# One load of the residual input, issued by GpSimd in place of SyncE, in an 8-core attention and FFN kernel

### Which function is being tuned?

```python
h = _layernorm(x) * (1 + ca) + sa
x = x + ga * attn(h)        # softmax(q (h Wk^T Wa^T)^T) (h Wv^T Wb^T)
h = _layernorm(x) * (1 + cb) + sb
x = x + gb * ffn(h)         # fake-quantized W_fc, exact gelu, fake-quantized W_proj, plus LoRA
# x: (4, 4096, 1024) f32; W_fc (4096, 1024), W_proj (1024, 4096)
# sa, ca, ga, sb, cb, gb = silu(c) @ wmod, one set per batch element
# fake quantization: w/scale is rounded, clipped and scaled again, scale = max|w| / 127
```

### Which lines change?

The load of 128 rows of x into `x_st0`, once per block of the attention stage, is issued from GpSimd's stream and not from SyncE's. Its place in the emission order, its wait and its semaphore are as before.

```diff
@@ in _emit_pv, part 0
             tB, evB = emit_trans(1, ic, s.alphaB, st["expB"], "s")
             st["transB_done"] = tB
             st["evB"] = evB
-            st["xd"] = em("sync", lambda e, ic=ic: e.dma_start(
+            st["xd"] = em("gpsimd", lambda e, ic=ic: e.dma_start(
                 out=s.x_st0[:], in_=s.x_in[ic * 128:(ic + 1) * 128, :]),
                 waits=[("v", st["x0"])], inc="d_xr")
```

### Where does the old version spend its time?

How to read it: one execution, slowest core, us unless ns; L and a number is a source line. 1 busy time by engine, 2 the same in 40 slices (tenths; PEclk the granted TensorE clock), 3 DMA queues, 4 the chain that set the end, 5 groups by cost and what they waited for, 6 DMA issues and landing times.

```text
span 2838.9 us, 24618 instructions; the slowest of 8 cores (2811.9 to 2838.9 us)
## 1 busy us (share of the span) xinstructions
PE 1708.3 (60%) x7994; PEld 759.9 (27%) x7994; DVE 996.0 (35%) x1745; ACT 756.1 (27%) x1290; POOL 456.8 (16%) x621
## 2 busy tenths in 40 slices
PE   4530403246565666576667567656617959779598
PEld 1110202122222322233333233333302323323233
DVE  3423333344444553445545554555310020210201
ACT  2320101132222221434443443344213132031230
POOL 0002222213333110222222222232100000000000
PEclk9865656567777787677788788878758979979799
DMA  4524233232222221112221322232152113221130
GB/s 140 173 54 130 85 122 112 89 97 69 67 71 71 67 71 38 56 63 89 86 75 67 100 78 71 69 101 74 55 180 82 52 60 89 74 68 54 60 101 30
DMA packets 90839, 233.37 MB, mean 82 GB/s; under 512 B 23860, under 2 KB 23989, under 8 KB 90696
## 3 DMA queue, kind: packets, MB, share of 16 engines
q1 hardware_dynamic: 55224, 126.77, 15.0%
q0 software_dynamic: 35488, 105.03, 11.2%
HBM read 193.85 MB, written 37.88 MB: 82 GB/s over the span
## 4 chain that ended last, share of the span: by engine, by line
PE 41%; DMA 19%; DVE 16%; issue 10%; ACT 9%; POOL 2%; SPq 1%; DVEq 1%; ACTq 0%; POOLq 0%
PE pE L1417 8%; PE pO L1459 8%; DMA amst<-wpj_in 5%; PE pO L1211 5%; PE pE L1113 5%; PE pE L1138 4%; DMA amst<-wfc_in 4%; ACT h_stage L742 3%; DMA wm<-wmod_in 3%; PE pE L755 2%; DVE amx L634 2%; ACT h L1381 2%; POOL q_sc L812 2%; PE pE L1425 1%; DMA wpjq_sc<-qbf 1%
## 5 line engine op out<-in xcount | busy, mean ns | idle before, releaser
L1417 PE MATMUL pE<-h,wfcst 128*128 128x512 bf16 x1024 | 244.8, 382 | 3.7 <-DVE lora L1397 3.7
L1459 PE MATMUL pO<-wpj_sb,hid 128*128 128x512 bf16 x1024 | 226.4, 379 | 15.8 <-DVE outb L1475 12.1
L949 POOL TENSOR_TENSOR qt<-qt,qkf 128x1024 f32<-128x1024 f32 x64 | 149.8, 2341 | 242.3 <-ACT qkf L943 242.3
L634 DVE TENSOR_REDUCE amx<-amst 128x1 f32<-128x256 f32 x256 | 106.6, 417 | 178.6 <-DMA amst<-wpj_in 102.9
L1211 PE MATMUL pO<-u_tm,alphaT 128*128 128x512 bf16 x512 | 145.7, 455 | 15.1 <-DVE alphaT L1090 15.1
L1113 PE MATMUL pE<-ak_fm,q_stg 128*128 128x512 bf16 x512 | 146.9, 458 | 0.5 <-DMA q_stg<-q_sc 0.5
L755 PE MATMUL pE<-h_stage,wkaT 128*128 128x512 bf16 x512 | 128.1, 417 | 30.0 <-ACT h_stage L742 30.0
L631 POOL DMA_DIRECT2D amst<-wfc_in x128 | 68.7, 537 | 452.9 <-DVE amx L639 324.7
L733 PE MATMUL pT<-idb,xnb 128*128 128x128 bf16 x256 | 32.4, 306 | 175.2 <-DVE xnb L721 175.2
L1432 ACT ACTIVATE hid<-pE,bfc_col 128x512 bf16<-128x512 f32 x128 | 88.0, 687 | 176.3 <-PE pE L1425 176.2
L1459 PEld LDWEIGHTS pO<-wpj_sb,hid 128*128 128x128 bf16 x1024 | 97.7, 98 | 137.9 <-issue 24.5
(11 more groups left out here) (190 smaller groups left out, 2612.1 us busy)
## 6 DMA issues: line engine op xcount, KB each, us to landing
wfcst<-wfcq_sc SPq DMA_DIRECT2D x128, 256.0 KB, 2.5
wm<-wmod_in SPq DMA_DIRECT2D x32, 768.0 KB, 4.3
x_st<-x_in SPq DMA_DIRECT2D x48, 512.0 KB, 3.9
amst<-wfc_in POOLq DMA_DIRECT2D x128, 128.0 KB, 2.6
amst<-wpj_in POOLq DMA_DIRECT2D x128, 128.0 KB, 2.6
wst<-wfc_in POOLq DMA_DIRECT2D x32, 512.0 KB, 3.6
wst<-wpj_in POOLq DMA_DIRECT2D x32, 512.0 KB, 4.4
wfcq_sc<-qbf POOLq DMA_DIRECT2D x32, 256.0 KB, 2.3
```

The costliest lines, as they stand in the source:

```text
L634: t_r = em("vector", lambda e, c0=c0, c1=c1, first=first, p=p: e.tensor_reduce(out=s.amx[:, (c0 if first else c1):(c0 if first else c1) + ...
L949: t_dd = em("gpsimd", lambda e, qt=qt, qkf=qkf: e.tensor_tensor(out=qt[:], in0=qt[:], in1=qkf[:], op=OP.subtract), waits=[("s", t_kf)], in ...
L1417: t_mm = em("tensor", lambda e, ic=ic, oc=oc, p=p, sl=sl: e.matmul(out=s.pE[:, sl * 512:(sl + 1) * 512], lhsT=wfcst[p][:, ic * 128:(ic + 1 ...
L1459: t_mm = em("tensor", lambda e, tt=tt, vc=vc, hc=hc: e.matmul(out=s.pO[:, vc * 512:(vc + 1) * 512], lhsT=hid[:, hc * 512 + tt * 128:hc * 5 ...
```

### How fast was the old version?

| | |
|---|---|
| time before, median of 2 runs | 2882.91 us (2848.18 and 2917.64) |
| profiled execution, its own time | 2840.47 us |
| its span, slowest core (core 7) | 2838.9 us |
| spans of the 8 cores | 2811.9 to 2838.9 us |
| mean granted TensorE clock of the cores | 0.781 to 0.791 |
| busy: PE / DVE / ACT / POOL | 60% / 35% / 27% / 16% of the span |
| attention stage | about 1128 to 2080 us of the span |
| software DMA queue (q0) | 105.03 MB, 11.2% of 16 engines |
| median from issue to landing: store of a W_fc tile (256 KB) / load of x (512 KB) | 2.3 us / 3.9 us |
| hardware DMA queue (q1) | 126.77 MB, 15.0% of 16 engines |

### Faster or slower?

The kernel needs nearly the same time, 0.35% less.

| | before | after |
|---|---|---|
| median of all timed runs | 2845.10 us (41 runs) | 2833.35 us (42 runs) |
| ratio after / before | | 0.9965, 95% interval 0.9948 to 0.9982 |
| profiled execution: its time, its span | 2840.47, 2838.9 us | 2833.62, 2832.1 us |
| block 0 to block 15 of attention, mean of 8 cores | 823.6 us | 811.8 us |
| the same, fastest and slowest core | 813.4 and 835.3 us | 808.8 and 819.5 us |

The kernel is 0.35% faster, about 10 us. The row on the blocks of attention is the time from the start of the first-half exponential (L1126) in block 0 to its start in block 15, read from the trace of each core. The mean falls by 11.8 us, so the stage holds the gain. In each kernel the trace is of one execution.

A forecast was written before the change was run, and what follows sets the result against it. In the attention stage TensorE waits once per block for the weight quantization chain, through a tile store's landing and ScalarE's L991. Winning 11 + 4, about 15 us of 2848, with part perhaps lost to a lower clock, gave 2837 us, range 2810 to 2878.

The forecast's parts named there:

- its sum: Attention stage: 11 us from ScalarE's first-half waits before L991 plus 4 us from second-half ones, about 15 us of 2848, 0.5%.
- The direction, the place and the path: Faster, by less of ScalarE's wait before L991, as the x load moves behind the next tile's store, about 20 us later.
- a lower clock: TensorE: part of the about 15 us gain may come back as a lower clock; no size given.
- The extra 16 issues on GpSimd: GpSimd, one issue more per block: 16 x 0.55 us = 8.8 us, paid in idle time.
- The q load and the x1 store still share the engines: Block end: both still share the engines with the tile store, so only part of ScalarE's waits before L991 is won.
- two thirds: ScalarE before L991, first half of the blocks: about two thirds of 16.0 us over 8 waits is won, 11 us.
- this limit: Second half of the blocks: VectorE is ready hardly sooner, so only a quarter of 17.9 us is won, 4 us.
- The strongest other side: GpSimd's software queue: x load delays tile stores and weight loads about 1 us per block; x1 store keeps landing long; 2864 us.

### Why was the prediction right, and where its sum was right by luck?

**The main cause.** At each block end the load of x, the load of the next q, the store of a quantized tile and the store of the sum left within 1.6 us of each other (the trace has them at 1565.43, 1565.85, 1566.40 and 1566.96 us), and ScalarE's last quantization step, in whose stream the attention work also stands, waited for that tile's store. With the x load (and with it the q load) out of this group, these waits fell from 31.9 to 6.9 us per core, and the 15 blocks from 823.6 to 811.8 us. With the x load alone moved later, still issued by SyncE, they took 812.5 us, and with the q load alone let go 814.3 us: the loads at the block end are the cause, and taking one of them away is enough for most of the gain. How it costs time is shown for half of the gain. A kernel that left all transfers where they were and only gave the tiles a sixth buffer, so that ScalarE need not wait, got 813.9 us. Two cores before the change and two after it lost about 10 us more in their first blocks, and none with the sixth buffer; without these cores the three kernels took 820.6, 809.3 and 813.9 us. So without the wait 6.6 of 11.3 us are won, all but about 0.6 of them as shorter gaps of TensorE (the stage's time less its matmuls; the sums stand below). The change shortened the gaps by about as much, 5.4 us; its other 5.9 us are matmuls that ran at a higher clock, and why they did is open.

Why a store in one queue lands late behind a load in another is told by the trace only as a size: that store took 5.23 us, the median of its group 2.3. The Trainium skill, page "DMA: Bandwidth & Descriptors", section "Queues, rings and completion order", says that the increment of a DMA's semaphore lands only after every earlier write of the same DMA engine, across its queues. By that the store waits for the data of the x and q loads, whichever queue they are in. The traces agree that the queue doesn't matter, for the waits fell to 7.3 us with both loads moved and left in SyncE's queue, and to 6.9 us with the x load in GpSimd's. Whether the store's data or only its semaphore came late, no run tells apart.

**The direction, the place and the path: right.** The prediction put the gain at ScalarE's wait in front of L991, by 15 us of 2848, and gave 2837 us and not 2833, since part might come back as a lower clock; that is a ratio of 0.9961. Measured were 2833 us and a ratio of 0.9965, about 10 us of 2845. The extra 16 issues on GpSimd were to cost 8.8 us of its idle time: its busy time rose by 9.9 us, and the stage got shorter. The x load lands 3.9 us after its issue as before, and nobody waits for it.

**"The q load and the x1 store still share the engines": wrong for q.** The q load left too, without being touched, because SyncE's program is in order and it had stood behind the x load's wait. With the q load alone let go the waits fell from 31.9 to 18.3 us; with the x load alone moved, to 9.9 us. The wait on the first half's stores did not fall by two thirds but wholly, 16.0 us to none on the slowest cores.

**The size: waiting was counted as time.** The sum took what goes from the wait as won. Row for row, on core 0 in one block, before the change:

```profile
1499.00 1.15 ACT L962 ACTIVATE qt<-qt,kcol 128x1024 f32<-128x1024 f32 x1
1502.47 1.15 ACT L991 ACTIVATE qbf<-qkf,kcol 128x1024 bf16<-128x1024 f32 x1 [2.32 <-DMA wfcq_sc<-qbf]
1503.71 0.63 ACT L943 ACTIVATE qkf<-qki 128x512 f32<-128x512 int32 x1
```

and after it:

```profile
1499.71 1.15 ACT L962 ACTIVATE qt<-qt,kcol 128x1024 f32<-128x1024 f32 x1
1500.77 1.13 ACT L991 ACTIVATE qbf<-qkf,kcol 128x1024 bf16<-128x1024 f32 x1
1503.63 0.63 ACT L943 ACTIVATE qkf<-qki 128x512 f32<-128x512 int32 x1 [1.73 <-DVE qki L940]
```

A wait of 2.32 us is gone, but the next instruction, L943, comes only 0.79 us sooner after L962 (4.71 against 3.92 us), since it now waits 1.73 us for VectorE. So the first 1.5 us of this wait (2.32 - 0.79) cost nothing. Taken as an estimate for all waits of the stage before L991, only 6.8 of their 31.9 us lie beyond 1.5 us each (mean of 8 cores), 0.7 us with the q load alone moved, and nothing after the change. That is near the 5.4 us by which the gaps got shorter, and it tells why most of the 25.0 us of waiting that went were worth no time, and why 13.6 us less with the q load alone moved still came with 9.3 us less of stage, against 11.8. The prediction saw this limit for the second half of the blocks and not for the first.

**The clock went the other way.** The prediction thought that part of the gain might come back as a lower TensorE clock. In the windows of two blocks on core 0 (us of the window, busy us of each engine, granted clock, DMA share, GB/s), each block's first logits and the product with u behind them, before:

```profile
1451.40:1460.70 9.30, 9.30 (x38) 3.84 (x37) 4.66 (x6) 4.60 (x5) 3.10 (x4) 0.76 0.23 86
1466.50:1475.00 8.50, 8.50 (x33) 3.58 (x34) 3.97 (x5) 4.36 (x5) 2.10 (x2) 0.82 0.19 64
1507.00:1515.80 8.80, 8.80 (x38) 3.73 (x36) 4.66 (x6) 4.59 (x5) 2.60 (x4) 0.80 0.25 89
1521.60:1531.60 10.00, 9.99 (x33) 3.94 (x34) 3.97 (x5) 4.41 (x5) 2.89 (x2) 0.70 0.17 53
```

and after:

```profile
1452.40:1461.50 9.10, 9.10 (x38) 3.81 (x37) 4.66 (x6) 4.60 (x5) 2.90 (x4) 0.78 0.26 87
1467.30:1475.70 8.40, 8.40 (x33) 3.53 (x34) 3.97 (x5) 4.38 (x5) 1.97 (x2) 0.83 0.22 67
1506.90:1516.10 9.20, 9.20 (x39) 3.91 (x37) 4.66 (x6) 4.59 (x5) 3.00 (x4) 0.77 0.25 87
1521.90:1530.30 8.40, 8.40 (x33) 3.53 (x34) 3.97 (x5) 4.36 (x5) 1.99 (x2) 0.83 0.25 88
```

Before, the 32 matmuls of the product take 8.5 us in one block and 10.0 us in the next, with granted clocks of 0.82 and 0.70; after, 8.4 us at 0.83 in both. The second block's logits went the other way, from 8.80 us at 0.80 to 9.20 us at 0.77, so that the four windows together lost 1.5 us (36.6 against 35.1). A mean of 1 would be 2.4 GHz throughout, 0.5 would be 1.2 GHz. Ahead of the second block's logits TensorE had stood idle for 9.15 us before the change and for 8.35 us after it, waiting for VectorE's copies of the transposes:

```profile
1506.21 1.01 PE L1082 MATMUL pT<-idb,alphaA 128*128 128x128 bf16 x8 [9.15 <-DVE alphaT L1090]
```

```profile
1506.13 1.01 PE L1082 MATMUL pT<-idb,alphaA 128*128 128x128 bf16 x8 [8.35 <-DVE alphaT L1090]
```

(the timeline of TensorE on core 0, before and after). Counted over the stage, 512 x the mean duration of the four groups of attention matmuls (L1113, L1138, L1211, L1224) is 852.9 us before and 846.5 us after, mean of 8 cores (matmuls overlap a little, so the sum is more than their stretch). So about 6.4 of the 11.8 us are matmuls that ran at the higher clock for more of their time, and the remaining 5.4 us are shorter gaps. Nearly all of the first part lies in the first half of the product with u (L1211), whose matmuls went from 449 to 436 ns in the mean. By stretches, from the first half's exponential (L1126) to the second half's (L1158) 6.5 us were lost, and from there to the next block's L1126, which holds the wait, 5.3 us. The sum of 15 us was near by luck: its one kind of term, waiting that turns into shorter gaps, was worth 5.4 us and not 15, and the 6.4 us of the matmuls were not in it. Without the cores that lost time in blocks 1 and 2 the matmuls took 848.8 us before and 842.9 us after the change, 843.9 us with the x load alone moved, 844.5 us with the q load alone moved (cores 0 to 5) and 843.3 us with both moved on SyncE, but 848.2 us with the sixth buffer. So this part came where a load had left the block end, and hardly where only the wait was gone. What sets the clock's pattern in a block was not isolated and stays open. The Trainium skill, page "TensorE: Matmul & The Clock Gate", section "Part 1: The HAM clock gate", says that the gate goes by how busy TensorE has lately been and that this reckoning doesn't start anew with the kernel, so that the point of the change-over depends on where the first matmul falls in it; no run here tests that.

**The strongest other side did not come.** It said that in the software queue the load would delay the tile stores and weight loads by 1 us per block, to 2864 us. The weight loads (of W_fc and of W_proj) land in 3.5 and 4.3 us in the median (3.6 and 4.4 before). It also said that the x1 store alone makes the landing long: with that store in place and x and q gone, the longest landing of a W_fc tile's store on core 7, between 1160 and 1610 us, is 3.2 us against 5.2.

### What carries over to other kernels?

In this kernel an engine's wait for a transfer cost only what it had beyond the wait that stood next in the same stream; look one instruction further before taking a wait as won. Taking an instruction out of an in-order queue also frees whatever stood behind its wait, and that may be as large a part of the effect as the thing moved. Where a wait on landings is the channel, one more buffer is worth a try beside moving transfers: here it gave 0.9922 without moving any, 10 us of that in the drain at the stage's end, where it freed another engine's wait than the one that it was made for. And when some cores of a trace have a slow stretch that moves from run to run, compare like cores: the mean of all eight had the sixth buffer 2.1 us behind the change in the stage, and it was 4.6 us.

### What was not expected?

The block time locks. After the change the last seven blocks take 382.3 to 382.4 us on all eight cores, 54.6 us each. On the one core before the change that was as short, the waits before L991 came to 27.6 us, and it took 382.3 us too, while the others took 382.7 to 392.0. Taking all waits away with the sixth buffer did not go below it, but gave 385.4 us on all eight cores. It looks as if a core keeps to a pattern of gap and granted clock in which small savings don't show; no run tests this. In the kernel before, in the changed one and in two of the four others, two to four cores also had blocks 1 and 2 with 23 to 25 us from L1126 to L1158, where the rest had 20.5 and 21.7 (a few 22.9 in block 2); those cores end the stage about 10 us later and set the time of the whole.
